# Ternary weights in quarters, a table load in another place, and two matmuls of ones fewer, in a two-layer cross-attention and feed-forward kernel on 8 cores

## The chip, the cores and the metric

One Trainium2 chip, one program on all 8 cores, each core with one batch element of 8. The metric is the device time in microseconds of the slowest core. PE is TensorE, DVE is VectorE, ACT is ScalarE, POOL is GpSimd, SP is SyncE, whose queue issues the DMAs.

## What is computed

Two layers, each a cross-attention and a feed-forward, on a stream x of 56 rows of 256 per core, with a context of 1500 rows of 128. Only the first feed-forward has ternary weights. The reference, cut to what matters:

```python
def layer_norm(x): return (x - mean(x)) / sqrt(var(x) + 1e-6)
def absmax_quant(x):
    gamma = max(abs(x), axis=-1)
    return clip(x * 128 / gamma, -128 + EPS, 128 - EPS) * gamma / 128
def ternarize_weights(w):
    gamma = mean(abs(w))
    return sign(round(w / (gamma + EPS))) * gamma
def bitlinear(x, w): return absmax_quant(layer_norm(x)) @ ternarize_weights(w).T
...
x = x + xattn0(_layernorm(x), ctx)                      # 16 heads of 128, rms norms
x = x + bitlinear(gelu(bitlinear(_layernorm(x), w_fc)), w_proj)   # 256 -> 1024 -> 256
x = x + xattn1(_layernorm(x), ctx, mask)                # 8 key/value heads
x = x + mixture_of_experts(_layernorm(x))
```

## The kernel before

Each engine has one hand-written list of instructions, in the order in which it runs them, tied to the others by semaphores. Nothing is scheduled: an instruction that waits holds all behind it on its engine.

The attention goes in units u of four heads; units 0 to 3 are the first layer, 4 to 7 the second. In `step(u)` the scores of a unit are made while the average over the context of the unit before is accumulated. `drain(u)` finishes a layer: exponentials and averages (`attend`, PE line 627) of the last unit, in four chunks for each half j of the heads (0 and 1), then for each half the reciprocal and the scaled average acN (`finish_half`, lines 1443 and 1444), its transpose on PE, the high half in float16 as a copy on ACT (line 1166) and the low half on DVE (`averages_low_half`, line 1424), the heads' values on PE (line 646), high and low half of them again (ACT line 1170, DVE `heads_low_half`, line 1436), the output projection (PE line 661) and its addition to the stream (`add_heads`, DVE line 1455). PE's attend(u, 1, 3), the last chunk, stands behind the projection of half 0; with it the semaphore `pv` reaches its last value.

The ternary weights are two matrices of 128 partitions by 2048 columns, w = 0 (`fc_sb`) and w = 1 (`pj_sb`), in float32 in SBUF. DVE makes each in two kinds of instruction: `ternary_below` (line 1484) compares the weights with the negative threshold and writes 0 or 1 to `tneg`, in one instruction of 2048 columns; `ternary` (line 1490) compares with the positive threshold and subtracts `tneg`, in two instructions of 1024 columns. The profile shows the result as ff_region. Matrix 0 is made in the first layer's drain, between the steps of half 0; matrix 1 in the feed-forward, around the low half of the transposed input (zT, line 1659) and ahead of the statistics of the hidden row (`bn_stats`, line 1665).

GpSimd's list in this stretch: low parts of the second layer's query weights (`low_parts`, line 417, in pieces of 512 columns: weights minus their float16 high part), those of wkT1, then the multiplication of ctxN by the mask (line 497, which waits for `pv`), then `ln_pow(1)` (line 427): it waits for `ln_var` from DVE and gives 1/sigma = lnv to the power of -1/2 for the normalisation ahead of the feed-forward. `ln_pow(2)` gives that of the hidden row and `ln_pow(3)` that ahead of the second layer. DVE's normalisation (line 1315, or 1670 for the hidden row) waits for it.

ACT loads its table for Gelu by hand (line 1155) in the drain, and goes on with the copies of the combined value and output weights (`value_out_copy`, lines 1045 and 1046), of which four stand ahead of the copy of zT (line 1243). PE runs matmuls of ones (`warm_up`, line 532) where it would be idle; eight of them stand behind the feed-forward.

Of the kernel before, what the change touches and what calls it, by code (L numbers as in the profile page):

```python
# [12 lines left out]
ALU = mybir.AluOpType  # L13
# [11 lines left out]
KK = DM // 128  # L25
HG = 4
NG = H // HG
# [7 lines left out]
FF = 4 * DM  # L35
# [28 lines left out]
def build(nc, x, xtg, ctxn, ctxt, mask, wq0, wk0, wkt0, wv0, wo0, fct, pjt,  # L64
          wq1, wkt1, wvt1, wo1, gu, wd, wd_tail, out):
    with ExitStack() as st:
# [124 lines left out]
        thr = sb("thr", [128, 2, 2])  # L191
# [332 lines left out]
        def _(pe):  # L524
# [336 lines left out]
            pe.wait_ge(tern[0], 2)  # L861
# [19 lines left out]
            pe.wait_ge(tern[1], 2)  # L881
# [9 lines left out]
            warm_up(8, 1)  # L891
# [79 lines left out]
        def _(act):  # L971
# [172 lines left out]
            def drain(u):  # L1144
# [7 lines left out]
                if u < NG:  # L1152
                    wq_high(1, 1, 1)
                    wkT1_high()
                    act.preload_act_table_set("gelu_and_others")
                else:
                    wd_high(1)
                    wd_high(2)
# [79 lines left out]
            drain(NG - 1)  # L1238

# [57 lines left out]
        def _(dve):  # L1297
# [183 lines left out]
            def ternary_below(w):  # L1481

                dve.wait_ge(thr_ready, 1)
                dve.tensor_scalar(tneg[w], (fc_sb, pj_sb)[w], thr[:, 1, w:w + 1], None, ALU.is_lt).then_inc(tern_neg, 1)

            def ternary(w, half):

                c = slice(half * FF, (half + 1) * FF)
                dve.wait_ge(tern_neg, w + 1)
                dve.scalar_tensor_tensor(out=tern16[:, w, c], in0=(fc_sb, pj_sb)[w][:, c], scalar=thr[:, 0, w:w + 1],  # L1490
                                         in1=tneg[w][:, c], op0=ALU.is_gt, op1=ALU.subtract).then_inc(tern[w], 1)
# [71 lines left out]
            def drain(u):  # L1563
# [8 lines left out]
                if u < NG:  # L1572
                    heads_low(u - 1)
                    ternary_scale()
                    ternary_below(0)
                add_heads(u - 1)
                for j in range(2):
                    finish_half(u, j)
                    averages_low_half(u, j)
                    if u < NG:  # L1580
                        if j == 0:
                            ternary(0, 0)
                        heads_low_half(u, j)
                        if j == 0:
                            ternary(0, 1)
                    add_heads(u, j)

# [69 lines left out]
            ternary_below(1)  # L1657
# [3 lines left out]
            ternary(1, 0)  # L1661
            ternary(1, 1)
# [5 lines left out]
            dve.tensor_scalar(lnv[:, :], mv[:, 1:2], 1e-6, None, ALU.add).then_inc(ln_var, 1)  # L1668
            dve.wait_ge(ln_rstd, 3)
# [139 lines left out]
```

## Time and profile before

| | us |
|---|---|
| median of two runs (209.65 and 212.8) | 211.22 |
| the profiled execution's own time | 211.16 |
| its span, core 3, the slowest | 209.4 |
| spans of the eight cores | 203.0 to 209.4 |
| busy PE, DVE, ACT, POOL | 175.4, 145.1, 141.4, 117.1 |

The profile is that of core 3 unless another is named. Times of rows are from the start of the core's span. An instruction's row gives its start and how long it took, from issue to end; where an instruction follows another at once, its start is recorded some 0.08 us before the end of the other. In brackets stands how long the engine was idle before it and what ended that. Rows of equal instructions in direct succession are merged (x2), with the time of all together. In the chain of waits (the work that ended last, followed back), each row has only the time that counts for the chain.

### The profile page before, as it was taken

Reading aid. Unit: us, or ns where it says so; the run is one execution under the profiler, and the core shown is the slowest. Engines: PE = TensorE matmul, PEld = TensorE weight load, DVE = VectorE, ACT = ScalarE, POOL = GpSimd, SP = SyncE. Lnnn points to the kernel's source line nnn. Section 1 sums busy time; section 2 is a strip of 40 time slices with the busy share of each in tenths; the row PEclk is TensorE's granted clock in tenths of the full one; section 3 lists DMA queues with packets and bytes.
Section 4 is the critical chain, followed back from the end, with each engine's and each line's share of the span. In section 5 each row is a group of like instructions: output and inputs, shape, how many; then the busy total and the mean of one; then the engine's idle time right before and its main releaser. Section 6 shows DMA issues by size and latency. Waiting matters only on the chain.

```text
span 209.4 us, 4613 instructions; the slowest of 8 cores (203.0 to 209.4 us)
## 1 busy us (share of the span) xinstructions
PE 175.4 (84%) x1841; PEld 142.0 (68%) x1841; DVE 145.1 (69%) x290; ACT 141.4 (68%) x264; POOL 117.1 (56%) x108
## 2 busy tenths in 40 slices
PE   0099999999979968889977895885699998989895
PEld 0055675777657868789766454785588897879794
DVE  2347978599979699797985886345575767673464
ACT  2469999776567587798752785284598989773062
POOL 2014899655568299487999310996007849357100
PEclk9999888888899999999999999997899999999999
DMA  4999998995000760000000000899300000000000
GB/s 67 301 219 288 308 326 282 355 279 209 0 3 2 232 269 3 0 0 3 3 2 2 0 0 0 283 296 331 132 0 3 0 0 3 0 6 0 0 6 11
DMA packets 6061, 22.11 MB, mean 106 GB/s; under 512 B 768, under 2 KB 2968, under 8 KB 5016
## 3 DMA queue, kind: packets, MB, share of 16 engines
q1 hardware_dynamic: 6040, 21.83, 33.7%
q8 instruction: 14, 0.23, 0.4%
q14 instruction: 7, 0.06, 0.1%
HBM read 21.77 MB, written 0.06 MB: 104 GB/s over the span
## 4 chain that ended last, share of the span: by engine, by line
PE 31%; DVE 26%; ACT 17%; POOL 12%; issue 8%; DMA 3%; SPq 0%; POOLq 0%; DVEq 0%
PE banks L552 9%; PE banks L627 6%; PE banks L596 5%; POOL wq_sb L417 5%; ACT S L1019 4%; DVE banks L1387 4%; DVE S L1405 4%; DVE S L1368 4%; DMA key_region<-ctxt 3%; ACT S L1065 3%; PE banks L527 3%; DVE ssq L1339 2%; POOL ff_region L417 2%; ACT S L1008 2%; POOL vo_region L417 2%
## 5 line engine op out<-in xcount | busy, mean ns | idle before, releaser
L627 PE MATMUL banks<-ctxN,S 125*112 125x129 f32 x384 | 52.1, 278 | 5.3 <-ACT S L1019 5.1
L627 PEld LDWEIGHTS banks<-ctxN,S 125*112 125x112 f32 x384 | 45.3, 176 | 8.8 <-ACT S L1019 6.5
L552 PE MATMUL banks<-key_region,ctxT 128*125 128x512 f16 x144 | 41.2, 434 | 5.0 <-DVE ctxT L1594 4.6
L596 PE MATMUL banks<-qk,ctxT 128*125 128x224 f16 x288 | 37.7, 275 | 6.4 <-DVE S L1368 3.2
L596 PEld LDWEIGHTS banks<-qk,ctxT 128*125 128x125 f16 x288 | 31.9, 146 | 9.7 <-DVE S L1368 4.6
L552 PEld LDWEIGHTS banks<-key_region,ctxT 128*125 128x125 f16 x144 | 21.4, 156 | 17.6 <-issue 7.8
L417 POOL TENSOR_TENSOR key_region<-key_region,gu_hi_sb 128x440 f16<-128x440 f32 (+1 forms) x20 | 21.2, 1065 | 20.2 <-ACT gu_hi_sb L989 16.4
L1019 ACT ACTIVATE S<-S 125x672 f32<-125x672 f32 x32 | 23.9, 763 | 9.2 <-DVE S L1405 8.7
L417 POOL TENSOR_TENSOR wq_sb<-wq_sb,wq_hi 128x512 f16<-128x512 f32 x14 | 17.8, 1281 | 11.3 <-ACT wq_hi L981 10.8
L1405 DVE TENSOR_TENSOR S<-S,banks 125x672 f32<-125x672 f32 x26 | 21.9, 847 | 2.7 <-ACT msp L1014 1.4
L1065 ACT ACTIVATE S<-banks,mbias 125x224 f32<-125x224 f32 x48 | 19.1, 454 | 4.4 <-PE banks L596 4.3
L1387 DVE TENSOR_TENSOR banks<-banks,S 125x448 f32<-125x448 f32 x28 | 17.6, 629 | 6.2 <-ACT S L1065 5.9
L1368 DVE TENSOR_TENSOR S<-banks,krstd 125x448 f32<-125x448 f32 x24 | 14.8, 615 | 2.6 <-PE banks L596 2.6
L417 POOL TENSOR_TENSOR vo_region<-vo_region,gu_hi_sb 128x512 f16<-128x512 f32 x12 | 14.5, 1223 | 2.4 <-ACT vo_region L1028 2.0
L1008 ACT ACTIVATE S<-banks 125x512 f32<-125x512 f32 x24 | 13.7, 612 | 2.5 <-PE banks L552 2.4
L444 POOL TENSOR_TENSOR sq_region<-sq_region 125x512 f32<-125x512 f32 x8 | 10.3, 1292 | 7.3 <-ACT sq_region L1008 7.1
L437 POOL TENSOR_TENSOR S<-S,msp 125x672 f32<-125x672 f32 x6 | 9.6, 1613 | 6.7 <-ACT msp L1014 6.7
L427 POOL TENSOR_TENSOR lnr<-lnv,mhalf 56x1 f32<-56x1 f32 x5 | 2.7, 545 | 18.7 <-DVE lnv L1313 11.6
L1339 DVE TENSOR_REDUCE ssq<-S 125x8 f32<-125x1024 f32 (+1 forms) x12 | 11.2, 942 | 2.2 <-ACT S L1008 2.2
L1008 ACT ACTIVATE sq_region<-banks 125x512 f32<-125x512 f32 x16 | 9.4, 594 | 4.4 <-PE banks L552 4.2
L532 PE MATMUL banks<-ones 128*128 128x128 f32 x86 | 12.4, 281 | 0.0
L417 POOL TENSOR_TENSOR ff_region<-ff_region,wq_hi 128x448 f16<-128x448 f32 (+2 forms) x8 | 8.2, 1036 | 6.9 <-ACT wq_hi L993 6.5
(200 smaller groups left out, 351.2 us busy)
## 6 DMA issues: line engine op xcount, KB each, us to landing
wq_sb<-wq SPq DMA_DIRECT2D x8, 512.0 KB, 15.4
key_region<-gu SPq DMA_DIRECT2D x2, 1760.0 KB, 17.3
vo_region<-wo SPq DMA_DIRECT2D x1, 2048.0 KB, 14.5
key_region<-wo SPq DMA_DIRECT2D x1, 2048.0 KB, 10.4
ff_region<-wd SPq DMA_DIRECT2D x1, 1664.0 KB, 8.1
key_region<-wk SPq DMA_DIRECT2D x4, 256.0 KB, 12.1
key_region<-wkt SPq DMA_DIRECT2D x2, 512.0 KB, 12.5
vo_region<-wv SPq DMA_DIRECT2D x1, 1024.0 KB, 15.3
```

The lines of the kernel that those rows point to most:

```text
L417: ins = pool.tensor_tensor(out[:, c], whole[:, c], high[:, c], ALU.subtract)
L532: pe.matmul(bank(b)[:, 0:128], ones[:, :], ones[:, :], start=True, stop=True)
L552: mm = pe.matmul(b[0:KP, :], ctxT16[:, lc, t * KP:(t + 1) * KP], wk16[:, lw, g * HG * HD:(g + 1) * HG * HD], start=(n == 0), stop=(n == 2))
L596: mm = pe.matmul(b[0:KP, j * QG:(j + 1) * QG], ctxT16[:, lc, t * KP:(t + 1) * KP], qk16[:, lq, c], start=(n == 0), stop=(n == 2))
L627: mm = pe.matmul(averages[:, j, :], S[:, u % 2, t, j * 2 * T:(j + 1) * 2 * T], ctxN[:, t, :], start=(t == 0), stop=(t == KT - 1))
L1008: act.activation(squares(j)[:, i % 2, :], key_bank(i)[0][0:KP, :], ACT.Square).then_inc(k_sq, 1)
L1019: act.activation(s, s, ACT.Exp).then_inc(exp, 1)
L1065: act.activation(S[:, u % 2, t, :], src, ACT.Identity, bias=mbias[:, t:t + 1], scale=float(HD) ** -0.5).then_inc(score1, 1)
L1339: dve.tensor_reduce(ssq[:, g, 2 * p:2 * p + 2, :].rearrange("p t h -> p (t h)"), sq, AX.X, ALU.add).then_inc(k_red, 1)
L1368: dve.tensor_tensor(S[:, u % 2, 2 * p:2 * p + 2, :].rearrange("p t (h q) -> p (t h) q", q=T), bank(ring[n % len(ring)])[0:KP, 0:2 * QG].re ...
L1387: dve.tensor_tensor(r, s[:, 0, :] if p == 1 and u < NG else r, s[:, p if p > 1 or u < NG else 0, :], ALU.max).then_inc(mstep, 1)
L1405: dve.tensor_tensor(s, s, bank(MAX_BANK)[0:KP, 0:QG].unsqueeze(1).broadcast_to([KP, CT, QG]), ALU.subtract).then_inc(sub_v, 1)
```

## The change

- `ternary_below` and `ternary` work on a quarter (512 columns). Matrix 0 in the drain: quarters 0 and 1 of the comparison ahead of `add_heads(u - 1)`, quarter 2 behind `finish_half(u, 0)`, quarter 3 behind the low half of acT, then quarter 0 of the product; quarter 1 behind oT's low half, quarters 2 and 3 behind `add_heads(u, 0)`. Matrix 1: comparison quarters 0 and 1 ahead of zT's low half, 2 and 3 behind, three quarters of the product ahead of the statistics, and the fourth behind lnv, ahead of the normalisation of the hidden row.
- ACT's load of the Gelu table stands behind the drain instead of inside it.
- Behind the feed-forward stand 6 matmuls of ones instead of 8.

```diff
@@ tensor
-            pe.wait_ge(tern[0], 2)
+            pe.wait_ge(tern[0], 4)
...
-            pe.wait_ge(tern[1], 2)
+            pe.wait_ge(tern[1], 4)
...
-            warm_up(8, 1)
+            warm_up(6, 1)
@@ scalar
                     wkT1_high()
-                    act.preload_act_table_set("gelu_and_others")
...
             drain(NG - 1)
+            act.preload_act_table_set("gelu_and_others")
@@ vector
+            TP = KK * FF // 4
+
+            def ternary_below(w, i):
+
+                c = slice(i * TP, (i + 1) * TP)
                 dve.wait_ge(thr_ready, 1)
-                dve.tensor_scalar(tneg[w], (fc_sb, pj_sb)[w], thr[:, 1, w:w + 1], None, ALU.is_lt).then_inc(tern_neg, 1)
+                dve.tensor_scalar(tneg[w][:, c], (fc_sb, pj_sb)[w][:, c], thr[:, 1, w:w + 1], None,
+                                  ALU.is_lt).then_inc(tern_neg, 1)
+
+            def ternary(w, i):
+
+                c = slice(i * TP, (i + 1) * TP)
+                dve.wait_ge(tern_neg, 4 * w + i + 1)
                 dve.scalar_tensor_tensor(out=tern16[:, w, c], in0=(fc_sb, pj_sb)[w][:, c], scalar=thr[:, 0, w:w + 1],
                                          in1=tneg[w][:, c], op0=ALU.is_gt, op1=ALU.subtract).then_inc(tern[w], 1)
@@ drain(u), vector
                     ternary_scale()
-                    ternary_below(0)
+                    for i in range(2):
+                        ternary_below(0, i)
                 add_heads(u - 1)
                 for j in range(2):
                     finish_half(u, j)
+                    if u < NG and j == 0:
+                        ternary_below(0, 2)
                     averages_low_half(u, j)
                     if u < NG:
                         if j == 0:
+                            ternary_below(0, 3)
                             ternary(0, 0)
                         heads_low_half(u, j)
                         if j == 0:
                             ternary(0, 1)
                     add_heads(u, j)
+                    if u < NG and j == 0:
+                        for i in range(2, 4):
+                            ternary(0, i)
```

VectorE in the first layer's drain, before: tneg is the result of the comparison, ff_region that of the product, thr the thresholds, rcol and acN come from `finish_half`, small is the stream.

```order
L1465 TENSOR_SCALAR thr<-gam 128x2
L1484 TENSOR_SCALAR tneg<-ff_region,thr 128x2048
L1455 SCALAR_TENSOR_TENSOR small<-banks,small 128x112
L1443 RECIPROCAL rcol<-banks 112x1
L1444 TENSOR_SCALAR acN<-banks,rcol 112x128
L1424 TENSOR_TENSOR acT<-banks,acT 128x112
L1490 SCALAR_TENSOR_TENSOR ff_region<-ff_region,thr,tneg 128x1024
L1436 TENSOR_TENSOR oT<-banks,oT 128x112
L1490 SCALAR_TENSOR_TENSOR ff_region<-ff_region,thr,tneg 128x1024
L1455 SCALAR_TENSOR_TENSOR small<-banks,small 128x112
L1443 RECIPROCAL rcol<-banks 112x1
```

The same place on VectorE in the changed program:

```order
L1487 TENSOR_SCALAR tneg<-ff_region,thr 128x512 x2
L1455 SCALAR_TENSOR_TENSOR small<-banks,small 128x112
L1443 RECIPROCAL rcol<-banks 112x1
L1444 TENSOR_SCALAR acN<-banks,rcol 112x128
L1487 TENSOR_SCALAR tneg<-ff_region,thr 128x512
L1424 TENSOR_TENSOR acT<-banks,acT 128x112
L1487 TENSOR_SCALAR tneg<-ff_region,thr 128x512
L1494 SCALAR_TENSOR_TENSOR ff_region<-ff_region,thr,tneg 128x512
L1436 TENSOR_TENSOR oT<-banks,oT 128x112
L1494 SCALAR_TENSOR_TENSOR ff_region<-ff_region,thr,tneg 128x512
L1455 SCALAR_TENSOR_TENSOR small<-banks,small 128x112
L1494 SCALAR_TENSOR_TENSOR ff_region<-ff_region,thr,tneg 128x512 x2
```

Three instructions have become eight; the last two stand between `add_heads(u, 0)` and `finish_half(u, 1)`.

VectorE in the feed-forward, before (zT is the transposed input, stats and mv are the statistics of the hidden row sq_region):

```order
L1484 TENSOR_SCALAR tneg<-ff_region,thr 128x2048
L1659 TENSOR_TENSOR zT<-banks,zT 128x112
L1490 SCALAR_TENSOR_TENSOR ff_region<-ff_region,thr,tneg 128x1024 x2
L1665 BN_STATS stats<-sq_region 56x6 x2
L1667 BN_AGGR mv<-stats 56x2
L1668 TENSOR_SCALAR lnv<-mv 56x1
L1670 TENSOR_SCALAR sq_region<-sq_region,mv,lnr 56x1024
```

And in the changed program:

```order
L1487 TENSOR_SCALAR tneg<-ff_region,thr 128x512 x2
L1671 TENSOR_TENSOR zT<-banks,zT 128x112
L1487 TENSOR_SCALAR tneg<-ff_region,thr 128x512 x2
L1494 SCALAR_TENSOR_TENSOR ff_region<-ff_region,thr,tneg 128x512 x3
L1679 BN_STATS stats<-sq_region 56x6 x2
L1681 BN_AGGR mv<-stats 56x2
L1682 TENSOR_SCALAR lnv<-mv 56x1
L1494 SCALAR_TENSOR_TENSOR ff_region<-ff_region,thr,tneg 128x512
L1685 TENSOR_SCALAR sq_region<-sq_region,mv,lnr 56x1024
```

Half of the comparison stands behind zT now, and the last quarter of the product between lnv and the instruction that waits for GpSimd's power of it.

## Rows read from the trace of the kernel before

**Rows 1.** The cores: span and mean granted clock of TensorE, the slowest core.

```profile
core 3: 209.4 us, clock 0.955
```

**Rows 2.** Chain of waits in order of time, 90 to 145: start us, us, what.

```profile
113.57 2.71 POOL ctxN L497
116.28 0.53 POOL lnr L427
...
116.84 0.54 DVE xn L1315
```

**Rows 3.** Timeline, VectorE, first layer's drain: start, us, engine, line, operation, [idle before <-releaser].

```profile
103.95 2.07 DVE L1484 TENSOR_SCALAR tneg<-ff_region,thr 128x2048 f16<-128x2048 f32 x1
...
106.31 0.35 DVE L1444 TENSOR_SCALAR acN<-banks,rcol 112x128 f32<-112x128 f32 x1
107.58 0.27 DVE L1424 TENSOR_TENSOR acT<-banks,acT 128x112 f16<-128x112 f32 x1 [0.92 <-ACT acT L1166]
107.77 1.46 DVE L1490 SCALAR_TENSOR_TENSOR ff_region<-ff_region,thr,tneg 128x1024 f16<-128x1024 f32 x1
109.15 0.26 DVE L1436 TENSOR_TENSOR oT<-banks,oT 128x112 f16<-128x112 f32 x1
109.33 1.99 DVE L1490 SCALAR_TENSOR_TENSOR ff_region<-ff_region,thr,tneg 128x1024 f16<-128x1024 f32 x1
...
111.43 0.15 DVE L1443 RECIPROCAL rcol<-banks 112x1 f32<-112x1 f32 x1
...
112.67 0.28 DVE L1424 TENSOR_TENSOR acT<-banks,acT 128x112 f16<-128x112 f32 x1 [0.70 <-ACT acT L1166]
...
116.03 0.15 DVE L1313 TENSOR_SCALAR lnv<-mv 56x1 f32<-56x1 f32 x1
```

**Rows 4.** Timeline, GpSimd, the same stretch, asked piece by piece.

```profile
103.77 1.16 POOL L417 TENSOR_TENSOR wq_sb<-wq_sb,wq_hi 128x512 f16<-128x512 f32 x1
105.01 2.02 POOL L417 TENSOR_TENSOR wq_sb<-wq_sb,wq_hi 128x512 f16<-128x512 f32 x1
106.99 1.15 POOL L417 TENSOR_TENSOR wq_sb<-wq_sb,wq_hi 128x512 f16<-128x512 f32 x1
108.22 2.02 POOL L417 TENSOR_TENSOR wq_sb<-wq_sb,wq_hi 128x512 f16<-128x512 f32 x1
110.20 2.13 POOL L417 TENSOR_TENSOR wkT_sb<-wkT_sb,wkT_hi 128x512 f16<-128x512 f32 x1
```

**Rows 5.** Timeline, VectorE, at the start, with GpSimd idle.

```profile
8.52 0.69 DVE L1470 SCALAR_TENSOR_TENSOR key_region<-key_region 128x512 f16<-128x512 f32 x1 [3.26 <-ACT key_region L977]
```

**Rows 6.** Timeline, VectorE of core 0: the normalisation ahead of the feed-forward.

```profile
114.27 0.54 DVE L1315 TENSOR_SCALAR xn<-banks,mv,lnr 56x256 f32<-56x256 f32 x1 [1.76 <-POOL lnr L427]
```

**Rows 7.** Timeline, VectorE of core 3, in the feed-forward.

```profile
118.36 1.27 DVE L1484 TENSOR_SCALAR tneg<-ff_region,thr 128x2048 f16<-128x2048 f32 x1
...
119.74 2.46 DVE L1490 SCALAR_TENSOR_TENSOR ff_region<-ff_region,thr,tneg 128x1024 f16<-128x1024 f32 x2
122.13 1.27 DVE L1665 BATCH_NORM_STATS2 stats<-sq_region 56x6 f32<-56x512 f32 x2
...
124.47 0.81 DVE L1670 TENSOR_SCALAR sq_region<-sq_region,mv,lnr 56x1024 f32<-56x1024 f32 x1 [0.66 <-POOL lnr L427]
...
126.74 0.99 DVE L1328 TENSOR_SCALAR sq_region<-sq_region,amx 56x512 f32<-56x512 f32 x2
```

**Rows 8.** Timeline, TensorE: attend(u, 1, 3), and the transposes behind the feed-forward.

```profile
109.86 0.90 PE L627 MATMUL banks<-ctxN,S 125*112 125x129 f32 x6
...
132.43 0.33 PE L527 MATMUL banks<-ident,xn 56*128 56x56 f32 x2 [0.31 <-DVE xn L1315]
```

**Rows 9.** Timeline, ScalarE: the table load and the first value copy.

```profile
105.98 1.28 ACT L1155 ACT_TABLE_LOAD   x1
...
114.65 0.60 ACT L1045 ACTIVATE vo_region<-banks 128x512 f16<-128x512 f32 x1 [1.02 <-PE banks L661]
```

**Rows 10.** Page, the span in 40 slices of 5.2 us: granted clock in tenths.

```profile
PEclk9999888888899999999999999997899999999999
```

More of the change, by code:

```diff
@@ L1479, in stream_low @@
                                   xn16[:, 0, :, :].rearrange("p k t -> p (k t)"), ALU.subtract).then_inc(xn_lo, 1)
-            def ternary_below(w):
+            TP = KK * FF // 4
+            def ternary_below(w, i):
+                c = slice(i * TP, (i + 1) * TP)
                 dve.wait_ge(thr_ready, 1)
-                dve.tensor_scalar(tneg[w], (fc_sb, pj_sb)[w], thr[:, 1, w:w + 1], None, ALU.is_lt).then_inc(tern_neg, 1)
-            def ternary(w, half):
-                c = slice(half * FF, (half + 1) * FF)
-                dve.wait_ge(tern_neg, w + 1)
+                dve.tensor_scalar(tneg[w][:, c], (fc_sb, pj_sb)[w][:, c], thr[:, 1, w:w + 1], None,
[3 more added lines that the diff above has]
+                dve.wait_ge(tern_neg, 4 * w + i + 1)
                 dve.scalar_tensor_tensor(out=tern16[:, w, c], in0=(fc_sb, pj_sb)[w][:, c], scalar=thr[:, 0, w:w + 1],
@@ L1656, in _ @@
             clip(xn[:, :], z_ready)
-            ternary_below(1)
+            for i in range(2):
+                ternary_below(1, i)
             dve.wait_ge(zT_hi, 1)
@@ L1660, in _ @@
                               zT16[:, 0, :, :].rearrange("p k t -> p (k t)"), ALU.subtract).then_inc(zT_lo, 1)
-            ternary(1, 0)
-            ternary(1, 1)
+            for i in range(2, 4):
+                ternary_below(1, i)
+            for i in range(3):
+                ternary(1, i)
             for n in range(2):
@@ L1668, in _ @@
             dve.tensor_scalar(lnv[:, :], mv[:, 1:2], 1e-6, None, ALU.add).then_inc(ln_var, 1)
+            ternary(1, 3)
             dve.wait_ge(ln_rstd, 3)
```

## The prediction

> **What bounds the kernel now.** I read three views in this order. First the cores: the profiled program ends on core 3 [rows 1]; its own time was 211.16 us, so 1.76 us lie around the span. It is 0.06 us from the median of the runs shown (211.22 us), and the sum below is made against it. Second the chain of waits around the change [rows 2]: before the second normalisation it runs through GpSimd, one low-part subtraction after another without a gap [rows 4], then the mask multiplication of ctxN (113.57), then the power that gives 1/sigma (116.28); VectorE starts the normalisation at 116.84. Third the two engines side by side in the drain. VectorE hands lnv over at 116.03 + 0.15 = 116.18 [rows 3], GpSimd's queue reaches its power at 116.28 [rows 2]: on core 3 the two arrive together. On core 0 VectorE had to wait 1.76 us there [rows 6] where the power's own latency is 0.66 (as in the FFN, 124.47 [rows 7]), so there GpSimd is 1.1 us late and a faster VectorE gains nothing. Even with no cost at all, the drain can give core 3 only 0.1 us.
>
> **What the big ternary instructions cost.** Alone, the comparison over 2048 columns takes 1.27 us and two products over 1024 take 2.46 us [rows 7]. In the drain, with GpSimd busy, the same instructions take 2.07, 1.46 and 1.99 us [rows 3]. Set beside GpSimd's pieces [rows 4] there is one pattern. The comparison is issued at 103.95 while a piece runs from 103.77 to 104.93; it ends at 106.02, 1.09 us after the piece. The piece issued at 105.01 takes 2.02 instead of 1.16 us and ends 1.01 us after the comparison. The first product (107.77) ends at 109.23, 1.09 us after the piece that ends at 108.14; the next piece (108.22) ends at 110.24, again 1.01 us later; the second product, issued only 0.10 us after the first had ended, finds that piece at work, waits for it and ends at 111.32, 1.08 us after it. The piece issued at 110.20 ends at 112.33, 1.01 us later. So the two engines take turns, a whole instruction at a time, and a piece that was waiting goes first as soon as VectorE's instruction ends.
>
> The Trainium skill, SBUF — State Buffer, "Who interferes with whom" and the section on its two sides, says that VectorE in a two-port mode or with two SBUF inputs and GpSimd share one port pair under an exclusive lock, not a split bandwidth. By that rule the trace agrees, and it speaks against this change: the price is per instruction, so smaller pieces pay it more often. With a bandwidth that was split, quarters would cost what halves do, and only the start-up overhead would be added.
>
> **The parts, in the drain.** The 3 instructions become 8. Time in the turn: 1.09/4 = 0.27 us for a quarter of the comparison, 1.09/2 = 0.54 for a quarter of the product (512 columns; alone such a form takes 0.69 [rows 5]). If a piece of GpSimd gets in between each two, every quarter ends 1.01 + 0.27 = 1.28 or 1.01 + 0.54 = 1.55 us after the one before. From the first turn, at 104.93, on:
> - comparison 0 ends at 105.20, comparison 1 at 106.48. add_heads, the reciprocal and acN, which stand behind them, end at about 107.12 instead of 106.66 [rows 3].
> - comparison 2 at 107.76; the first half of acT's low part follows acN by 0.70 (the gap of the second half, 112.67, where no table load is in the way [rows 3]) plus its own 0.28: about 108.1. comparison 3 at 109.04, product 0 at 110.59.
> - oT's low part then ends at about 110.77, not 109.41 [rows 3]. TensorE's projection and attend(u, 1, 3) wait for it; that piece ends at 110.76 now [rows 8] and at 112.1 then.
> - product 1 at 112.14. GpSimd has by now done all its pieces and, with pv at 112.1, starts the ctxN multiplication, 2.71 us long [rows 2]: to about 114.9. Product 2 waits for it and ends at 115.5; product 3 follows alone at 116.1 (pitch 0.61: two products of 1024 have one of 1.19, half of it and a little start-up).
> - finish_half(u, 1), queued behind it, starts its reciprocal at about 116.0 instead of 111.43 [rows 3]: **4.6 us late**. All that follows in the drain is a chain over VectorE, TensorE and ScalarE, so lnv comes at 120.8 and the normalisation at 121.4, not 116.84. GpSimd is free by then.
>
> On core 0, and cores like it, 1.1 us of the shift vanish in the wait that they have now: some 3.5 to 4.2 us remain.
>
> **In the feed-forward** GpSimd idles until lnv, so the quarters are not held. A comparison quarter alone costs about 0.53 with a pitch of 0.45 (the clip of 56x512, 0.99 for two, is the nearest row [rows 7]); four are 1.8 instead of 1.19. Three products at 0.61 are 1.83 instead of 2.38. Together 0.06 more ahead of the statistics, so these start as now (122.13). The last product goes behind lnv, into the 0.66 us in which VectorE waits for the power. It takes 0.69 alone: lower bound 0.05. If it and the power (0.53 [rows 2]) take turns, 0.5 is lost. I take +0.3, nearer to the upper end because each row with both engines at work showed turns.
>
> **Table load.** 1.28 us, now at 105.98, ahead of the first acT copy [rows 9]. Taking it away there makes VectorE's wait for acT 0.70 instead of 0.92, which is in the steps above. Behind the drain it lies in a gap of 1.02 us ahead of the first value copy (114.65): 0.3 us spill over onto the copies ahead of zT. That delays TensorE's first products of the feed-forward, while VectorE, with 3.6 us of ternary work, is the later one: 0. Without that cover it would cost 0.3.
>
> **Two matmuls of ones.** TensorE ends them and then idles 0.31 us until xn [rows 8]. Removing 2 of 8 lengthens that idle time: 0. The granted clock is 0.9 or more in all slices from 57 to 141 us [rows 10]; if it fell for the lack of them, a cost would appear, not a gain.
>
> **Sum.** Core 3: 4.6 + 0.3 = 4.9; cores like core 0: 3.8 to 4.5. The end is set by whichever core is slowest, so I take 4.6: 211.16 + 4.6 = **215.8 us**.
>
> **Rivals.**
> 1. *Adjacent quarters keep the turn.* Three of the eight stand directly behind another. For it: VectorE issues the next one some 0.08 us before the earlier is recorded as ended, and the product that lost its turn in the rows had another instruction ahead of it. Against it: GpSimd's piece was waiting longer, and nothing in the rows shows it passed over. Then the comparisons end at 105.6, 106.9 and 108.2, product 0 at 108.85, product 1 at 110.4, products 2 and 3 at 112.6: finish_half(u, 1) is 1.1 us late on core 3, hidden on core 0. With 0.3 from the feed-forward: 211.16 + 1.0 = 212.2 us.
> 2. *ctxN's multiplication starts after both last quarters.* It decides by whether product 2 is issued before pv lets GpSimd go, about 0.1 us apart. Products 2 and 3 end by 113.5: 2.1 late, 213.5 us.
> 3. *Not slower: the change does what it says.* Short instructions fit in, the 0.92 us in which VectorE waits for acT now [rows 3] is filled, finish_half comes earlier. The point that decides: whether a quarter behind another takes its bare 0.45 or 0.61 beside a busy GpSimd. GpSimd's queue still ends at 116.81, so the gain is 0.1 us in the drain and nothing in the feed-forward: 211.1 us. No row of the drain has such a duration.
> 4. *The clock too.* TensorE idles some 4 us more in the drain; if a slice behind it (5.2 us) goes at 0.7 of 2.4 GHz, as one does now at 141 us [rows 10], 1.6 us more: 217.4 us.
>
> **Numbers.** Main case 0.57, rival 1 0.20, rival 2 0.10, rival 3 0.07, rival 4 0.06. About 2% (4.2 us, so 207.0 and 215.4) is what a measurement of this kernel can tell from no change. The main case has its own range, 214.3 to 217.0, by 0 or 0.5 in the feed-forward and 3.5 to 4.6 in the drain; some 0.65 of it lies above 215.4. Slower: 0.57 x 0.65 + 0.06 = 0.43, and 0.02 for mishaps. Faster by over 2% needs 4 us, more than all of VectorE's waiting there: 0.03. The rest, 0.52, is the same. The range leaves out rival 3 and the slow end of rival 4: 211.5 to 217.8.
>
> **What the changed profile would show.** Comparison quarters of more than 1 us and product quarters of about 1.5 us in the drain; GpSimd's pieces at 1.3 to 1.6 us; the reciprocal of the second half 4 to 5 us later; no wait for the power beyond 0.66 us on any core; in the feed-forward quarters of 0.5 and 0.7 us. Wrong, if two adjacent quarters stand 0.3 to 0.6 us apart while a piece of GpSimd waits (rival 1), or if no quarter is stretched (rival 3).

## Result and profile after

The changed kernel is slower: a median of 215.88 us (215.01 to 218.48, 11 runs) against 210.60 us for the kernel before beside it (209.65 to 212.80, 10 runs), a ratio of 1.028 with a 95% interval of 1.022 to 1.034. The forecast was 215.8 us, 4.6 us slower.

The cores of the changed kernel's profiled execution, span and granted clock; core 3 had 209.4 us before [rows 1]:

```profile
core 3: 215.5 us, clock 0.933
core 4: 209.4 us, clock 0.948
core 5: 212.3 us, clock 0.949
```

VectorE's timeline in the first drain, changed kernel, core 3 (to be held against [rows 3]):

```profile
103.69 2.57 DVE L1487 TENSOR_SCALAR tneg<-ff_region,thr 128x512 f16<-128x512 f32 x2
...
106.82 0.73 DVE L1487 TENSOR_SCALAR tneg<-ff_region,thr 128x512 f16<-128x512 f32 x1
107.61 0.28 DVE L1424 TENSOR_TENSOR acT<-banks,acT 128x112 f16<-128x112 f32 x1
107.80 1.05 DVE L1487 TENSOR_SCALAR tneg<-ff_region,thr 128x512 f16<-128x512 f32 x1
108.77 1.63 DVE L1494 SCALAR_TENSOR_TENSOR ff_region<-ff_region,thr,tneg 128x512 f16<-128x512 f32 x1
...
110.51 1.46 DVE L1494 SCALAR_TENSOR_TENSOR ff_region<-ff_region,thr,tneg 128x512 f16<-128x512 f32 x1
...
112.08 3.98 DVE L1494 SCALAR_TENSOR_TENSOR ff_region<-ff_region,thr,tneg 128x512 f16<-128x512 f32 x2
115.97 0.16 DVE L1443 RECIPROCAL rcol<-banks 112x1 f32<-112x1 f32 x1
```

And GpSimd's, the same stretch, piece by piece (to be held against [rows 4]):

```profile
103.52 1.15 POOL L417 TENSOR_TENSOR wq_sb<-wq_sb,wq_hi 128x512 f16<-128x512 f32 x1
104.75 1.23 POOL L417 TENSOR_TENSOR wq_sb<-wq_sb,wq_hi 128x512 f16<-128x512 f32 x1
105.93 1.34 POOL L417 TENSOR_TENSOR wq_sb<-wq_sb,wq_hi 128x512 f16<-128x512 f32 x1
107.35 1.22 POOL L417 TENSOR_TENSOR wq_sb<-wq_sb,wq_hi 128x512 f16<-128x512 f32 x1
108.53 1.33 POOL L417 TENSOR_TENSOR wkT_sb<-wkT_sb,wkT_hi 128x512 f16<-128x512 f32 x1
109.94 1.49 POOL L417 TENSOR_TENSOR wkT_sb<-wkT_sb,wkT_hi 128x512 f16<-128x512 f32 x1
112.09 2.75 POOL L497 TENSOR_TENSOR ctxN<-ctxN,mask_f 125x1536 f32<-125x1536 f32 x1 [0.67 <-PE banks L627]
```

Read the two together by the ends. A piece ends at 104.67; the next at 105.98, and the pair of comparisons that was issued at 103.69 ends at 106.26, 0.28 us after that. A piece ends at 107.27, comparison 2 at 107.55; a piece at 108.57, comparison 3 at 108.85; a piece at 109.86, product 0 at 110.40; a piece at 111.43, product 1 at 111.97. Each comparison ends 0.28 us after a piece, each product 0.54, whether another quarter stands directly in front of it or not. The last two products meet ctxN's multiplication, whose start is recorded 0.01 us after that of product 2, and take 3.98 us: product 2 alone takes 3.31 and ends 0.55 us after the multiplication, so it was the one that waited. On cores 1, 2, 4 and 6 one more piece stood in the way, and the two took 4.61 us.

The rest of the stretch, by windows of the changed kernel and then of the one before. The borders are the issue of the comparison, the second half's reciprocal (in the changed kernel, acN behind it), the first normalisation, the hidden row's and the third. Columns: length, busy PE, weight loads, DVE, ACT, POOL, then the granted clock, the DMA share and GB/s.

```profile
103.69:116.17 12.48, 6.09 (x66) 5.32 (x61) 12.36 (x16) 2.56 (x5) 10.25 (x7) 1.00 0.00 1
116.17:122.03 5.86, 5.46 (x35) 4.41 (x36) 1.91 (x7) 4.00 (x8) 0.55 (x1) 0.71 0.01 1
122.03:130.10 8.07, 7.07 (x30) 3.74 (x29) 7.45 (x17) 6.02 (x13) 0.99 (x1) 1.00 0.01 2
130.10:138.24 8.14, 5.58 (x58) 4.89 (x58) 5.03 (x12) 3.36 (x6) 0.58 (x2) 0.72 0.05 13
```

```profile
103.95:111.43 7.48, 6.08 (x65) 5.31 (x61) 6.53 (x10) 3.83 (x6) 7.32 (x5) 1.00 0.01 3
111.43:116.84 5.41, 4.33 (x36) 2.88 (x36) 2.07 (x10) 2.72 (x7) 5.29 (x4) 1.00 0.01 2
116.84:124.47 7.63, 6.63 (x27) 3.46 (x26) 6.80 (x13) 5.58 (x12) 0.54 (x1) 1.00 0.00 0
124.47:131.83 7.36, 5.19 (x66) 4.39 (x65) 5.02 (x11) 3.79 (x7) 0.57 (x2) 1.00 0.06 13
```

So core 3's 6.1 us go to: the turns, from the comparison's issue to the reciprocal, 12.28 instead of 7.48 (+4.80); the rest of the drain, 6.06 instead of 5.41 (+0.65), at a granted clock of 0.71; the feed-forward to the hidden row's normalisation, 8.07 instead of 7.63 (+0.44); from there to the third normalisation 8.14 instead of 7.36 (+0.78), again with a lower clock, 0.72; and -0.57 outside (the stretch began 0.26 earlier, and the program behind it took 0.31 less).

In the drain TensorE waited 3.96 us for acN, where it had waited 0.59. Behind that wait its clock stood at the half level (1.2 GHz of 2.4) for part of the stretch, and the row that follows the wait shows it: four records of ones in 1.09 us, where the same four took 0.62 us before. TensorE, changed kernel, then the kernel before:

```profile
116.57 0.44 PE L527 MATMUL banks<-ident,acN 112*128 112x112 f32 x1 [3.96 <-DVE acN L1444]
116.80 1.09 PE L532 MATMUL banks<-ones 128*128 128x128 f32 x4
```

```profile
112.02 0.31 PE L527 MATMUL banks<-ident,acN 112*128 112x112 f32 x1 [0.59 <-DVE acN L1444]
112.17 0.62 PE L532 MATMUL banks<-ones 128*128 128x128 f32 x4
```

In the feed-forward, where GpSimd has nothing to do, the same quarters are cheap: two comparisons 0.87 us, three products 2.08. VectorE, changed kernel:

```profile
123.56 0.87 DVE L1487 TENSOR_SCALAR tneg<-ff_region,thr 128x512 f16<-128x512 f32 x2
125.33 2.08 DVE L1494 SCALAR_TENSOR_TENSOR ff_region<-ff_region,thr,tneg 128x512 f16<-128x512 f32 x3
```

The product that was put behind lnv did not hide. GpSimd's power took 0.99 us beside it, where it is 0.54 alone, and the hidden row's normalisation came 1.11 us after lnv's end, not 0.66 [rows 7]. GpSimd and VectorE, changed kernel:

```profile
121.45 0.55 POOL L427 TENSOR_TENSOR lnr<-lnv,mhalf 56x1 f32<-56x1 f32 x1 [6.61 <-DVE lnv L1313]
129.08 0.99 POOL L427 TENSOR_TENSOR lnr<-lnv,mhalf 56x1 f32<-56x1 f32 x1 [7.08 <-DVE lnv L1682]
```

```profile
128.92 0.73 DVE L1494 SCALAR_TENSOR_TENSOR ff_region<-ff_region,thr,tneg 128x512 f16<-128x512 f32 x1
130.10 0.80 DVE L1685 TENSOR_SCALAR sq_region<-sq_region,mv,lnr 56x1024 f32<-56x1024 f32 x1 [0.44 <-POOL lnr L427]
```

With the hidden row so much later, TensorE idles 2.10 us ahead of the row's transposes, where it idled 1.66. TensorE, changed kernel, then the kernel before:

```profile
132.96 0.96 PE L527 MATMUL banks<-ident,sq_region 56*128 56x56 f32 x8 [2.10 <-DVE sq_region L1328]
```

```profile
127.33 0.91 PE L527 MATMUL banks<-ident,sq_region 56*128 56x56 f32 x8 [1.66 <-DVE sq_region L1328]
```

The experiments ran on three other chips, where whole runs of one and the same kernel lay up to 11 us apart, since a die's cores sometimes run at a lower clock through most of the span. A few microseconds can't be read from such totals, so what follows rests on stages of the eight cores; the totals are given beside them. The table has medians over the eight cores of one profiled execution each, in us, from starts in VectorE's timeline: T to R is from gam, the first of the threshold's instructions, to the second half's reciprocal; T to N to the first normalisation; the power's gap is from the end of lnv to the hidden row's normalisation; N to N3 from the first to the third normalisation. The last column is a second measure, from all runs: the median span of the cores whose mean granted clock was 0.95 or more, less the same median of the kernel before on the same chip (205.7, 205.6 and 205.5 us). These are the cores at full clock in what follows, and the differences are uncertain by about 1 us. The changed kernel has none, as no such spans of the kernel before stand beside its runs.

| kernel | T to R | T to N | power's gap | N to N3 | span against before |
|---|---|---|---|---|---|
| before | 8.16 | 14.66 | 0.65 | 15.09 | 0 |
| changed | 13.30 | 19.60 | 1.10 | 16.02 | |
| drain_whole | 8.30 | 13.73 | 1.10 | 16.16 | +1.1 |
| ffn_whole | 13.10 | 19.39 | 0.65 | 15.26 | +4.2 |
| quarters_in_place | 12.15 | 17.66 | 0.66 | 15.58 | +3.6 |
| mask_later | 10.99 | 16.41 | 1.10 | 15.99 | +3.1 |
| table_and_warm | 8.23 | 14.20 | 0.65 | 15.39 | +0.1 |
| pool_held | 7.31 | 17.80 | 1.10 | 16.50 | +5.0 |
| before_mask_later | 8.17 | 13.58 | 0.65 | 15.47 | -1.1 |
| before_mask_later_5 | 8.23 | 13.64 | 0.66 | 15.20 | -0.5 |
| gaps_used | 7.43 | 13.23 | 0.65 | 15.05 | -0.7 |
| gaps_used_5 | 7.46 | 13.23 | 0.66 | 14.84 | -0.3 |
| more_ones | 7.18 | 13.45 | 0.66 | 14.74 | -1.4 |

### The profile page after: what moved, and what is told of

It reads as the page before. It is cut to its first block, busy times and chain, and to the rows that moved or that the text cites. A ratio compares the mean times of both kernels' runs of the same rounds, so it can differ in the third digit from the quotient of the medians.

```text
span 215.5 us, 4615 instructions; the slowest of 8 cores (209.4 to 215.5 us)
## 1 busy us (share of the span) xinstructions
PE 178.8 (83%) x1837; PEld 145.6 (68%) x1837; DVE 151.6 (70%) x300; ACT 141.6 (66%) x264; POOL 115.8 (54%) x108
## 4 chain that ended last, share of the span: by engine, by line
DVE 38%; PE 35%; ACT 13%; issue 7%; POOL 3%; DMA 2%; POOLq 0%; SPq 0%; DVEq 0%; ACTq 0%
PE banks L552 9%; PE banks L627 6%; DVE banks L1387 6%; DVE S L1368 5%; DVE S L1405 4%; ACT S L1065 4%; PE banks L596 4%; PE banks L527 4%; DVE ssq L1339 4%; DVE ff_region L1494 4%; ACT S L1019 3%; PE banks L532 3%; DMA key_region<-wk 2%; POOL ff_region L417 2%; DVE tneg L1487 2%
## 5 line engine op out<-in xcount | busy, mean ns | idle before, releaser
L417 POOL TENSOR_TENSOR wq_sb<-wq_sb,wq_hi 128x512 f16<-128x512 f32 x14 | 16.4, 1178 | 11.3 <-ACT wq_hi L981 10.8
L427 POOL TENSOR_TENSOR lnr<-lnv,mhalf 56x1 f32<-56x1 f32 x5 | 3.2, 634 | 25.5 <-DVE lnv L1313 18.4
L1008 ACT ACTIVATE S<-banks 125x512 f32<-125x512 f32 x24 | 13.6, 604 | 2.5 <-PE banks L552 2.5
L532 PE MATMUL banks<-ones 128*128 128x128 f32 x82 | 14.8, 328 | 0.0
L532 PEld LDWEIGHTS banks<-ones 128*128 128x128 f32 x82 | 13.4, 238 | 1.2 <-issue 1.0
```

The lines of the kernel that those rows point to most:

```text
L417: ins = pool.tensor_tensor(out[:, c], whole[:, c], high[:, c], ALU.subtract)
L532: pe.matmul(bank(b)[:, 0:128], ones[:, :], ones[:, :], start=True, stop=True)
L1008: act.activation(squares(j)[:, i % 2, :], key_bank(i)[0][0:KP, :], ACT.Square).then_inc(k_sq, 1)
```

## Experiments

**drain_whole.** The changed kernel with matrix 0 as before (n is the number of quarters that an instruction covers):

```diff
                     ternary_scale()
-                    for i in range(2):
-                        ternary_below(0, i)
+                    ternary_below(0, 0, 4)
...
                     finish_half(u, j)
-                    if u < NG and j == 0:
-                        ternary_below(0, 2)
...
-                            ternary_below(0, 3)
-                            ternary(0, 0)
+                            ternary(0, 0, 2)
                         heads_low_half(u, j)
                         if j == 0:
-                            ternary(0, 1)
+                            ternary(0, 2, 2)
                     add_heads(u, j)
-                    if u < NG and j == 0:
-                        for i in range(2, 4):
-                            ternary(0, i)
```

> The changed kernel, but matrix 0 is made in the drain as before: one comparison of 2048 columns, two products of 1024. Quarters in the feed-forward, the table load and the 6 matmuls of ones stay. Theory (turns, paid per instruction while GpSimd has pieces waiting): the 4.5 us of the drain come back, and the half-clock stretch behind the idle TensorE goes with them; the reciprocal of the second half about 7.7 us behind the comparison's issue, as before (before 7.5, changed 12.3). What stays is 0.45 us of the product that meets the power: 211.1 us. Rival (the price lies in the feed-forward, the table load or the clock): 213 us or more.

The drain is that of before: T to R 8.30, the reciprocal 7.4 us behind the comparison's issue on core 5. From the thresholds to the first normalisation the granted clock is 1.00 on the six cores whose clock was not low for most of the span (in the changed kernel 0.74 to 0.91), so the half-clock stretch there goes with TensorE's long wait. The power's gap stays at 1.10. The other low stretch stays too: from the hidden row's normalisation to the third, five of the six cores have a granted clock of 0.68 to 0.79 and take 8.1 to 8.3 us, where every core of the kernel before takes 7.4 at 1.00. So that part of the loss does not come from the drain.

The total was not the 211.1 us expected: 216.26 us, a ratio of 1.026 (1.008 to 1.044) beside a kernel before that scattered from 210.1 to 217.3. But in each of its six runs two cores or more were at 0.84 to 0.86 of the clock, and the total is theirs; in the runs of the kernel before that the ratio uses, none was. The other cores lie 1.1 us above the kernel before, where the changed kernel's total lies 5.3 above.

**ffn_whole.** The changed kernel with matrix 1 as before:

```diff
-            for i in range(2):
-                ternary_below(1, i)
+            ternary_below(1, 0, 4)
             dve.wait_ge(zT_hi, 1)
...
-            for i in range(2, 4):
-                ternary_below(1, i)
-            for i in range(3):
-                ternary(1, i)
+            ternary(1, 0, 2)
+            ternary(1, 2, 2)
...
-            ternary(1, 3)
             dve.wait_ge(ln_rstd, 3)
```

> The changed kernel, but matrix 1 is made in the feed-forward as before: one comparison, two products, none behind lnv. Theory: only the 0.45 us of the product that stands in the way of the power come back; the wait between lnv's end and the hidden row's normalisation is 0.66 again (1.11 changed): 215.4 us. The drain shows the same turns, and the clock still falls behind it. Rival (the last product hides under the power, and the feed-forward's extra 1.2 us is all clock): no change, 215.9 us, and the interval stays at 1.11 us for another reason.

The gap is 0.65 again on all eight cores, so it was the product behind lnv. From the hidden row's normalisation to the third, the stage takes 7.4 to 7.7 us, against 7.6 to 8.3 in the changed kernel; TensorE idles 1.5 to 1.7 us ahead of it and not 2.10, yet seven of eight cores still have a granted clock of 0.81 to 0.87 there. The total was 218.94 us (214.8 to 222.2) beside the scattered 213.5, too wide to hold against the 215.4 expected. One core gave more than was asked. On core 5 T to R was 10.54, on the seven others 13.0 to 13.5. There TensorE's last chunk of averages took 1.61 us instead of 0.90, so pv and ctxN's multiplication came later than the two last products, which took 1.40 us together where core 3 of the same program has 3.98. VectorE and GpSimd of core 5:

```profile
108.94 1.40 DVE L1494 SCALAR_TENSOR_TENSOR ff_region<-ff_region,thr,tneg 128x512 f16<-128x512 f32 x2
110.26 0.15 DVE L1443 RECIPROCAL rcol<-banks 112x1 f32<-112x1 f32 x1
```

```profile
109.89 3.06 POOL L497 TENSOR_TENSOR ctxN<-ctxN,mask_f 125x1536 f32<-125x1536 f32 x1 [1.61 <-PE banks L627]
```

This is rival 2 of the prediction, on 1 of 8 cores: the core with the slower chunk reached the reciprocal at least 2.5 us earlier than the others.

**quarters_in_place.** The kernel before, its big instructions cut where they stand (an index counts a half of the columns in the old lines of `ternary` and a quarter in the new ones, so the unchanged `ternary(0, 0)` now covers 512 columns):

```diff
-                    ternary_below(0)
+                    for i in range(4):
+                        ternary_below(0, i)
...
                             ternary(0, 0)
+                            ternary(0, 1)
                         heads_low_half(u, j)
                         if j == 0:
-                            ternary(0, 1)
+                            ternary(0, 2)
+                            ternary(0, 3)
```

> The kernel before, but in the drain each big instruction is cut where it stands: four comparisons in a row, two products in place of each product. Nothing else changes. Theory (a waiting piece of GpSimd goes in between any two, adjacent or not): comparisons end 1.3 us apart, products 1.5 us apart, GpSimd has run its pieces before the last product, and ctxN's multiplication stands in the way of one of them; the reciprocal of the second half comes 4 to 5 us later than before, 215 us. Rival 1 (adjacent quarters keep their turn; only the new places cost): 0.5 to 1 us later, 211 us.

Here all quarters are adjacent, so rival 1 (they keep their turn) and the theory are farthest apart. VectorE of core 0:

```profile
102.73 5.27 DVE L1487 TENSOR_SCALAR tneg<-ff_region,thr 128x512 f16<-128x512 f32 x4
...
109.54 2.70 DVE L1494 SCALAR_TENSOR_TENSOR ff_region<-ff_region,thr,tneg 128x512 f16<-128x512 f32 x2
```

Four comparisons take 5.27 us, 1.3 each, where the one of 2048 columns takes 2.07 [rows 3]. Rival 1 is out. T to R is 4.0 us longer than before. The expected meeting with ctxN did not take place on any core: the two last products took 1.40 us, and on core 0 VectorE then waited 0.83 us for TensorE, whose last chunk of averages took 1.61 us instead of 0.90. So the size is right and one of its terms is not. Cutting alone, with no instruction moved, makes most of the loss: 4.0 of 5.1 us of T to R, 3.0 of 4.9 of T to N. Total 218.24 us (212.4 to 222.4).

**mask_later.** The changed kernel, with ctxN's multiplication behind the three powers in GpSimd's list:

```diff
+            ln_pow(1)
+            ln_pow(2)
+            ln_pow(3)
             pool.wait_ge(mask_ready, 1)
             pool.wait_ge(pv, NG)
             pool.tensor_tensor(ctxN[:, :, 0:CD], ctxN[:, :, 0:CD], mask_f[:, :].unsqueeze(2).broadcast_to([KP, KT, CD]),
                                ALU.mult).then_inc(ctx_masked, 1)
-            ln_pow(1)
-            ln_pow(2)
-            ln_pow(3)
```

> The changed kernel, but GpSimd multiplies ctxN by the mask behind the third power (ahead of the second layer) and not ahead of the first. Theory: products 2 and 3 in the drain then have nothing to wait for, GpSimd having run out of pieces, and take 1.3 us together in place of 3.98; the reciprocal comes 2.7 us earlier than in the changed kernel, unless TensorE's last chunk of averages then sets it. It is 2.0 to 2.7 us faster than the changed kernel: 213.3 us. Rival (long rows there are start-up or a wait on TensorE): no change, 215.9 us.

Against the changed kernel T to R falls by 2.3 us, T to N by 3.2. On core 0 the two last products still meet the last piece and take 2.12 us together, not 1.3:

```profile
107.25 2.12 DVE L1494 SCALAR_TENSOR_TENSOR ff_region<-ff_region,thr,tneg 128x512 f16<-128x512 f32 x2
109.30 0.15 DVE L1443 RECIPROCAL rcol<-banks 112x1 f32<-112x1 f32 x1
```

Total 219.34 us (213.8 to 220.6), too scattered for the 213.3 expected; the profiled execution itself took 213.84.

**table_and_warm.** The kernel before with the change's other two parts:

```diff
-            warm_up(8, 1)
+            warm_up(6, 1)
...
-                    act.preload_act_table_set("gelu_and_others")
...
             drain(NG - 1)
+            act.preload_act_table_set("gelu_and_others")
```

> The kernel before with two of the change's parts alone: the table load behind the drain, and 6 matmuls of ones instead of 8 behind the feed-forward. Theory: neither is on the path. From the thresholds to the normalisation 13.7 us on cores where GpSimd is in time, 14.7 where it is late; hidden row to the third normalisation 7.4; the first value copy 0.3 us late with nothing behind it. 0 us in all, the same time as before. Rival (the table load delays the feed-forward, or the matmuls of ones held the clock up behind it): 0.3 to 1.5 us more.

210.88 against 210.96 us, a ratio of 0.997 (0.992 to 1.002): nothing, as the terms of the prediction said.

**pool_held.** The changed kernel, with GpSimd kept out of the way:

```diff
             for i in range(2):
+                if i == 1:
+                    pool.wait_ge(tern[0], 4)
                 for k in range(KK):
                     wq_low(1, k, i)
```

> The changed kernel, but GpSimd waits with the second half of its low parts (6 pieces) and with ctxN until all four quarters of matrix 0 are made. Theory (the quarters are dear only because a piece waits): quarters of the comparison take 0.4 to 0.5 and those of the product 0.6 to 0.7 us wherever GpSimd is idle; the reciprocal of the second half comes 7 to 7.5 us after the thresholds, where 13.1 to 13.5 stood in the changed kernel. GpSimd then ends late (6 pieces and ctxN, 10 us behind the last quarter), so the normalisation waits for it: 15 to 16 us after the thresholds instead of 19.2 to 19.8, and the whole about 3.5 us less than the changed kernel. Rival (the quarters are slow for another reason, such as their own start-up or TensorE): they stay at 1 us and more.

The same quarters on an idle GpSimd, VectorE of core 0, then GpSimd:

```profile
101.62 0.88 DVE L1489 TENSOR_SCALAR tneg<-ff_region,thr 128x512 f16<-128x512 f32 x2
...
104.63 0.47 DVE L1489 TENSOR_SCALAR tneg<-ff_region,thr 128x512 f16<-128x512 f32 x1
105.02 0.74 DVE L1496 SCALAR_TENSOR_TENSOR ff_region<-ff_region,thr,tneg 128x512 f16<-128x512 f32 x1
...
106.80 1.40 DVE L1496 SCALAR_TENSOR_TENSOR ff_region<-ff_region,thr,tneg 128x512 f16<-128x512 f32 x2
...
118.61 0.54 DVE L1317 TENSOR_SCALAR xn<-banks,mv,lnr 56x256 f32<-56x256 f32 x1 [5.74 <-POOL lnr L427]
```

```profile
108.28 4.74 POOL L417 TENSOR_TENSOR wq_sb<-wq_sb,wq_hi 128x512 f16<-128x512 f32 x4 [6.78 <-DVE ff_region L1496]
```

0.47 and 0.74 us instead of 1.05 and 1.63. That is the cause, shown directly. T to R is 7.31 on six cores (7.72 on the two at a lower clock), 6 us less than in the changed kernel with the same instructions on VectorE. T to N was expected at 15 to 16 and is 17.8: the 10 us from the last quarter to GpSimd's power were right, but I had taken too early a start for them. The price of holding GpSimd comes back as 5.74 us of VectorE's waiting for it, and behind that wait the feed-forward up to the hidden row's normalisation takes 8.9 to 9.1 us at a granted clock of 0.60 to 0.71, where the changed kernel takes 8.1 at 1.00. So the stages give 1.8 us back up to the first normalisation and lose 0.5 behind it. The expected gain of 3.5 us over the changed kernel is not there: the cores at full clock lie 5.0 us above the kernel before (total 220.1 to 220.8 in three runs).

**before_mask_later**, and **before_mask_later_5** with more runs. The kernel before with the edit of mask_later:

> The kernel before, with ctxN's multiplication on GpSimd behind the third power. Theory: GpSimd is no longer late at the first power, the wait for it is 0.66 us on all cores, and the cores that waited 1.76 gain 1.1; those that waited 0.66 gain nothing. 0.5 to 1 us faster than before. Rival (the multiplication collides later): no change.

> The kernel before with ctxN's multiplication behind the third power, once more, in more rounds. Theory: the cores that wait 1.76 us for the power gain 1.1, the others nothing: 0.5 to 1 us faster than before, a ratio of 0.995 to 0.998. The earlier ratio of 0.987 was too large for the stages that were measured.

The wait for the power is 0.66 us on all eight cores of both, where six of eight had 1.76 in the kernel before and four of eight in table_and_warm, and T to N is 13.6 to 13.7 on all. Ratios 0.987 (0.976 to 0.998) and 0.990 (0.973 to 1.007): faster or equal; the 1.1 us that the stage shows are 0.5%, and the two measurements do not resolve it.

**gaps_used**, and **gaps_used_5** with more runs. The kernel before with that edit, and on VectorE and ScalarE (indices as in quarters_in_place):

```diff
-                    ternary_below(0)
+                    ternary_below(0, 0, 4)
                 add_heads(u - 1)
                 for j in range(2):
                     finish_half(u, j)
                     averages_low_half(u, j)
+                    if u < NG and j == 1:
+                        ternary(0, 2)
                     if u < NG:
-                        if j == 0:
-                            ternary(0, 0)
                         heads_low_half(u, j)
-                        if j == 0:
-                            ternary(0, 1)
+                        ternary(*(0, 0, 2) if j == 0 else (0, 3))
                     add_heads(u, j)
+                if u < NG:
+                    ternary_below(1, 0)
...
-            ternary_below(1)
+            ternary_below(1, 1, 3)
...
                         act.activation(oT16[:, u % 2, 0, c], heads_half[j], ACT.Copy).then_inc((oT_hi_first, oT_hi)[j], 1)
+                        if j == 0:
+                            act.preload_act_table_set("gelu_and_others")
```

> A version meant to beat both: the kernel before with ctxN's multiplication behind the third power; matrix 0 with one comparison, its first product of 1024 behind oT's low half of half 0 instead of ahead of it, and the other 1024 columns as two quarters inside half 1, where VectorE waits for ScalarE 0.7 us each time and GpSimd is running out of pieces; one quarter of matrix 1's comparison in the wait ahead of the normalisation; the table load between the halves. Theory: the reciprocal of half 1 comes 1.0 us earlier than before (7.2 us after the thresholds, set by TensorE), the quarters in the gaps cost nothing once GpSimd is idle; the normalisation 12.5 to 13 us after the thresholds where it was 13.7 to 14.7: 1.2 to 2 us faster than before. Rival (a piece of GpSimd still meets a quarter in a gap): 1 us of that is lost.

> The kernel gaps_used once more, in more rounds. Theory: 0.9 to 1.4 us from the thresholds to the first normalisation and 0.3 in the feed-forward: a ratio of 0.991 to 0.995.

T to R is 7.2 to 7.5 as expected. T to N is 13.2 to 13.5, not 12.5 to 13: in half 1 the quarters still met GpSimd's last pieces (1.14 and 1.45 us on core 1, 0.74 alone), as its rival said. First normalisation to hidden row: 7.37 instead of 7.63 on seven of eight cores. Ratios 0.993 (0.988 to 0.998) and 0.983 (0.965 to 1.000). Against the kernel before the stages give 1.5 and 1.7 us, the spans 0.7 and 0.3: faster or equal, and whether the 1.2 to 2 us expected are there stays open.

**more_ones.** gaps_used with TensorE kept busy ahead of the hidden row's transposes:

```diff
             pe.wait_ge(h_act, 2)
-            warm_up(4, 1)
+            warm_up(9, 1)
```

> The kernel gaps_used with 9 matmuls of ones instead of 4 ahead of the hidden row's transposes, so that TensorE idles 0.3 us there and not 1.7. Theory (a half-clock stretch at the feed-forward's second product follows that idle time on most cores): the granted clock from the hidden row's normalisation to the third normalisation is 1.00 on more cores, and that stretch takes 7.4 us instead of 7.4 to 8.1; 0.3 us faster than gaps_used. Rival: the stretch falls all the same and the matmuls of ones, at half the clock, come late for the transposes: 0 to 1 us slower than gaps_used.

TensorE's idle time there is 0.28 us on core 0, where gaps_used has 1.39:

```profile
121.10 2.17 PE L532 MATMUL banks<-ones 128*128 128x128 f32 x18
123.56 0.91 PE L527 MATMUL banks<-ident,sq_region 56*128 56x56 f32 x8 [0.28 <-DVE sq_region L1329]
```

From the hidden row's normalisation to the third the granted clock is 1.00 on seven cores and 0.90 on one, and the stage takes 7.4 us on all eight. In gaps_used it is 1.00 on three and 0.78 to 0.85 on five, 7.4 to 8.1 us; in gaps_used_5, on the same chip as more_ones, 1.00 on four, 0.90 on one and 0.79 to 0.86 on three, 7.4 to 7.9 us. N to N3 is 14.74 on seven of eight. 210.66 us beside 215.55: a ratio of 0.981 (0.970 to 0.992). That ratio flatters it, as both runs of the kernel before that it rests on had cores at 0.86 to 0.94 of the clock. The spans of the cores at full clock give 1.4 us less than before and the stages 1.6, so this version is faster than the kernel before by about that, and so than the changed one. Its lead over gaps_used_5 (212.08 us) lies within the scatter of the totals; the stage carries the claim.

## Why the prediction was right, and where it missed

- **What bounds.** GpSimd's queue in time on core 3 and 1.1 us late on core 0 and others (six of eight; core 7 was in time as well): confirmed by before_mask_later, where no core has the 1.1 us.
- **Turns, a whole instruction at a time, paid per instruction.** Confirmed by the changed kernel's rows, by quarters_in_place (size alone) and by pool_held (GpSimd alone removed). The reciprocal was forecast at 116.0 and stood at 115.97; counted from the comparison's issue, 12.1 us forecast and 12.28 found. By the Trainium skill, SBUF — State Buffer, "Who interferes with whom", whoever issues first has the shared pair for the whole instruction. The rows agree: each piece that a quarter waited for is recorded as started before that quarter, which ends 0.28 or 0.54 us after it. Only for product 2, recorded 0.01 us ahead of the multiplication that it waited for, do the starts not tell who was first.
- **ctxN in the way of product 2.** It cost some 2.7 us of the drain (3.98 for the two products instead of 1.3); mask_later took 2.3 back. That the order can turn, as rival 2 said, is shown by ffn_whole's core 5; there it took a chunk that was 0.7 us longer.
- **The product behind lnv.** Forecast 0.3, between 0.05 and 0.5; found 0.44. The size was off, towards the upper end; the turn was complete.
- **Table load and two matmuls of ones: 0.** Confirmed, 0.997.
- **The clock: 0 in the sum, 1.6 in rival 4 at a chance of 0.06.** This term was mis-sized. The step failed that took everything behind the late reciprocal as an unchanged chain: the 4 us wait was foreseen, but not that it costs on every core. TensorE waited 3.6 to 4.6 us for acN, between the thresholds and the first normalisation the granted clock was 0.74 to 0.91 on all eight cores, where it had been 1.00, and the way from the reciprocal to the normalisation took 0.65 us more on core 3 and up to 0.9 on others. drain_whole shows the link. Core 3 lost another 0.78 us behind the hidden row's normalisation, and this is not the drain's doing, since drain_whole has it too. The longer idle time of TensorE there (2.10 us instead of 1.66), which comes with the product behind lnv, is a part of it as more_ones and ffn_whole make likely; how large a part stays open, as the low stretch appears at 1.66 us as well (seven of eight cores of ffn_whole, none of the kernel before).
- **The cores where GpSimd had been late.** Forecast 3.5 to 4.2 us to the normalisation; found 4.5 on cores 0 and 5 and 5.1 on cores 1, 2, 4 and 6 (T to N against 14.7). The wait of 1.76 us fell to 0.66 as forecast, but the clock, and on four cores one more piece, took it back.
- **The signs.** Three of the four comparison quarters took over 1 us (2.57 for the first two together, 1.05 for the last), the third, issued late in a piece, 0.73; product quarters 1.63 and 1.46; pieces 1.15 to 1.49 us; no wait for the first power beyond 0.67 us on any core; quarters of 0.44 and 0.69 us in the feed-forward, where the statistics started as forecast no later than before.
- **The total.** The mechanism was right; that 215.8 lies 0.1 us from the measured 215.88 is luck, as two errors cancel. It was built on 211.16, while the kernel before has a median of 210.60 in ten runs; and the clock's part was left out. The step in time was forecast as 4.6 us and was 5.3; on core 3 it was 6.1 where 4.9 had been summed. The chances leaned the other way: 0.52 for a step of less than 2%, 0.45 for slower by more; it was 2.8%. The rival that ended on the other side (short instructions fit in) is refuted by the rows of 1.05 and 1.63 us.

## What to carry to other kernels

Before cutting VectorE instructions like these (a comparison of float32 weights, a product with two inputs in SBUF) to fill gaps, look at GpSimd in the same stretch. If it has pieces waiting, each extra cut cost up to one of its pieces here (1.0 us), and the long GpSimd instruction in reach cost its whole length (2.75 us). Either keep such instructions large, or place them where GpSimd is idle. The time in which VectorE waits for a result of GpSimd looks free and is not such a place. And a delay on the chain can cost more than its own length: here TensorE's wait of 4 us was followed by a lower clock that took 0.65 to 0.9 us more.

## What was not expected of the hardware

- A piece of GpSimd gets in between two VectorE instructions issued back to back, without a gap: four comparisons at 1.3 us each in quarters_in_place. The prediction gave the other way a chance of 0.20.
- A power over one column, 56x1, takes 0.99 us instead of 0.54 beside a product on VectorE: it ended 0.42 us after that product, so even so small a GpSimd instruction waited it out.
- With a chunk at half the clock on TensorE (1.61 us instead of 0.90) a core was 2.5 us earlier at the reciprocal than its neighbours, as it changed who came first.
- A stretch at a lower granted clock that fell somewhere behind the feed-forward on five of eight cores vanished from that stage on seven of eight when 5 more matmuls of ones filled TensorE's idle 1.4 us. With 2.1 us idle there, as in the changed kernel and mask_later, all sixteen cores had a granted clock of 0.69 to 0.86.
